# A Swin-style image kernel on one core: value products in 16 tiles, normalizations on GpSimd, joined maxima, and another order of the stages

## The chip, the core and the metric

The kernel runs on one core of a Trainium2 chip. The metric is the device time of one execution in microseconds (us). A core has TensorE (PE in the profile; PEld is its weight load), VectorE (DVE), ScalarE (ACT), GpSimd (POOL) and SyncE (SP, which here only issues DMAs). Each engine runs its own instructions in order; semaphores order them against each other. TensorE writes to PSUM, GpSimd sees only SBUF.

## The reference, cut to what matters

The input is 32 images of 56x56 tokens with 48 channels. Three blocks follow each other (t = 0, 1, 2), the first and the third with windows shifted by 3. One block is, in fp32:

```
xn  = layernorm(x)
q, k, v = xn @ w_qkv + b            # 7x7 windows, 6 heads of 8 channels
a   = softmax(q k^T / sqrt(8) + relative bias (+ mask if shifted))
x   = x + (a v) @ w_proj + b
x   = x + gelu(layernorm(x) @ w1 + b1) @ w2 + b2     # 48 -> 192 -> 48
```

## The kernel before

**Tiling.** A step is one strip of 7 image rows of two images: 392 tokens (8 windows of 49) of each, channels on the partitions, image 0 in partitions 0 to 47 and image 1 in 64 to 111. There are 128 steps per block and 384 in all. Inside a step the 8 windows are split twice: `wh` is the left or right half of the strip (4 windows each), `half` is the first or second two windows of such a half. So a step has four quarters (half, wh). The 6 heads are split in two partition halves (`hh`).

**Stages.** A software pipeline is written out by hand. In each iteration every engine runs one list of stages, and each stage belongs to a step that lies 0 to 6 behind the newest (s0 is the newest, s5 is five older). `sweep` writes 7 iterations out, loops over bodies of 40 iterations per block, and writes the rest out. The stages of one step are:

- layernorm 1: `center1` (PE), `square1` (ACT), `var1` (PE), `log_var1` and `inverse_std1` (ACT), `normal1` (x times 1/std, into window order);
- attention: `query_key` (PE), `evac_k`, `evac_q` (DVE, PSUM to SBUF with bias), `spread_k` (POOL, K by head), `value` (PE), `evac_va`, `evac_vb` (DVE), `scores` per half (PE), `add_bias` per quarter (DVE), `maxima` per quarter (DVE), `less_maximum` per quarter (POOL, subtracts the maximum in place), `turn_scores` per quarter (PE transposes), `exponentials` per quarter (ACT), `sums` and `attend` (PE), `log_sums`, `inverse_sums` (ACT), `normal_o` (DVE), `project` (PE), `residual1` (DVE);
- layernorm 2 and MLP: `center2`, `square2`, `var2`, `log_var2`, `inverse_std2`, `normal2`, `up` and `up_c` (PE, 192 hidden channels in two parts), `hidden_ab` and `hidden_c` (ACT, gelu), `down_ab`, `down_c` (PE), `residual2` (DVE).

**What sets the order.** Nothing is scheduled by a tool when it runs: the order is that of the `iteration` function of each engine. PSUM has four pairs of banks (`pS` 0-1, `pS` 2-3, `pA`, `pB`), and `HOME` gives each stage's output a pair. A PE stage may overwrite a pair only when the engine that reads the earlier contents has finished, which is what the waits ahead of each stage in PE's `iteration` say. `scores` uses both pairs of `pS`. ScalarE needs another function table for gelu than for Exp and Ln: `hidden_c` brings the first table load of a step, and `normal_table` behind `hidden_ab` loads the other back. Squares run with either.

**Names and lines of the trace.** L1052 value, L1064 scores, L1076 turn_scores, L1088 attend, L1100 sums, L1110 project, L1006 center1 (from xin) and center2 (from x), L1014 var1 (into pS) and var2 (into pA), L1131 up, L1142 up_c, L1037 query_key, L1152 down_ab, L1162 down_c; L762 add_bias, L775 maxima, L801 evac_va and evac_vb, L828 normal1, L864 normal2; L463 less_maximum, L449 spread_k; L520 square, L558 exponentials, L575 hidden_ab, L582 hidden_c with its table load, L585 normal_table. An fp32 product appears as two weight-load and two matmul records.

ScalarE's order around the change and TensorE's wait ahead of turn(1,1) are:

```
hidden_c(s5); square1(s0); hidden_ab(s5); normal_table(); exponentials(s3, 1, 1) ...      # ACT
pe.wait_ge(hAB_done, gv(s5, 1, 1)); turn_scores(s3, 1, 1)                                 # PE
```

Of the kernel before, what the change touches and what calls it, by code (L numbers as in the profile page):

```python
# [10 lines left out]
D = C // HEADS  # L11
# [65 lines left out]
def build(nc, A, out):  # L77
# [3 lines left out]
    with ctx:  # L81
# [110 lines left out]
        HOME = dict(ctr1=0, var1=1, qk=1, value=3, attend=0, sums=1, project=2, ctr2=0, var2=2, up=3, upc=2, down=2, turn00=3, turn01=1, turn10=2, turn11=3)  # L192
# [4 lines left out]
        def strided(ap, dims):  # L197
# [34 lines left out]
        bias_done, mx_done, sub_done, turn_mm, exp_done = (  # L232
            [[sem(f"{n}{h}{wh}") for wh in range(2)] for h in range(2)]
            for n in ("bias_done", "mx_done", "sub_done", "turn_mm", "exp_done"))
# [193 lines left out]
        def _(pool):  # L428
# [28 lines left out]
            def less_maximum(j, half, wh):  # L457
                b = j.mod(2)
                w = J * wh + 2 * half
                pool.wait_ge(mx_done[half][wh], gv(j, 1, 1))  # L460
                s = strided(S[:, b, w, 0, 0, 0:1], [[KEYS, 4 * HP], [1, N]])
                m = strided(mx[:, b, w, 0, 0:1], [[1, 4 * HP], [0, N]])
                pool.tensor_tensor(s, s, m, ALU.subtract).then_inc(sub_done[half][wh], 1)  # L463

            def iteration(s0, s1, s2, s3, s4, s5, s6):
                if s1:
                    spread_k(s1, 1)
                if s0:
                    spread_k(s0, 0)
                if s1:  # L470
                    less_maximum(s1, 0, 1)
                if s1:
                    less_maximum(s1, 1, 0)
                if s1:
                    less_maximum(s1, 1, 1)
                if s1:
                    less_maximum(s1, 0, 0)
# [4 lines left out]
        def _(act):  # L482
# [104 lines left out]
            def iteration(s0, s1, s2, s3, s4, s5, s6):  # L587
                if s5:
                    hidden_c(s5)
                if s0:  # L590
                    square1(s0)
                if s5:
                    hidden_ab(s5)
                    normal_table()
                if s3:
                    exponentials(s3, 1, 1)
                if s0:
                    log_var1(s0)
                if s4:
                    square2(s4)  # L600
                if s0:
                    inverse_std1(s0)
                if s3:
                    exponentials(s3, 0, 0)
                if s4:
                    log_var2(s4)
                if s4:
                    inverse_std2(s4)
                if s3:
                    log_sums(s3)  # L610
                if s3:
                    inverse_sums(s3)
                if s2:
                    exponentials(s2, 1, 0)
                if s2:
                    exponentials(s2, 0, 1)
# [18 lines left out]
        def _(dve):  # L635
# [131 lines left out]
            def maxima(j, half, wh):  # L767
                b = j.mod(2)
                w = J * wh + 2 * half
                dve.wait_ge(bias_done[half][wh], gv(j, 1, 1))  # L770
                if not j.before(2):
                    dve.wait_ge(sub_done[half][wh], gv(j, 1, -1))
                s = strided(S[:, b, w, 0, 0, 0:1], [[KEYS, 4 * HP], [1, N]])
                m = strided(mx[:, b, w, 0, 0:1], [[1, 4 * HP]])
                dve.tensor_reduce(m, s, AX.X, ALU.max).then_inc(mx_done[half][wh], 1)  # L775
# [18 lines left out]
            def evac_v(j, hh):  # L794
# [21 lines left out]

            def normal1(j):

                t, s = j.t, PH[j.t]["shift"]
                dve.wait_ge(rs1_done, gv(j, 1, 1))  # L820
                if not j.before(1):
                    dve.wait_ge(q_mm, gv(j, 1, 0))
                    dve.wait_ge(v_mm, gv(j, 1, 0))

                def windows(p0, n, j0, c0, w):

                    src = [[WIN, n], [W, WIN], [1, w]]
                    return dve.tensor_tensor(  # L828
                        strided(xn1[:, p0, 0, j0:j0 + 1], [[N, n], [WIN, WIN], [1, w]]),
                        strided(xin[:, j.mod(XB), c0:c0 + 1], src), strided(rs1[:, c0:c0 + 1], src), ALU.mult)  # L830

                if s:
                    windows(0, P - 1, 0, s, WIN)
                    windows(P - 1, 1, 0, W - WIN + s, WIN - s)
                    ins = windows(P - 1, 1, WIN - s, 0, s)
                else:
                    ins = windows(0, P, 0, 0, WIN)
                ins.then_inc(xn1_done, 1)
# [20 lines left out]
            def normal2(j):  # L859
                dve.wait_ge(rs2_done, gv(j, 1, 1))  # L860
                if not j.before(1):
                    dve.wait_ge(up_mm, gv(j, 1, 0))
                    dve.wait_ge(upc_mm, gv(j, 1, 0))
                dve.tensor_tensor(xn2[:, :], x1[:, j.mod(2)].rearrange("p r c -> p (r c)"), rs2[:, :], ALU.mult)\  # L864
                   .then_inc(xn2_done, 1)

# [11 lines left out]
            def iteration(s0, s1, s2, s3, s4, s5, s6):  # L878
                if s4:
                    normal_o(s4)  # L880
                if s1:
                    evac_k(s1)
                if s1:
                    evac_q(s1)
                if s4:
                    residual1(s4)
                if s2:
                    add_bias(s2, 1, 1)
                if s2:
                    add_bias(s2, 1, 0)  # L890
                if s2:
                    maxima(s2, 1, 1)
                if s2:
                    maxima(s2, 1, 0)
                if s5:
                    residual2(s5)
                if s1:
                    add_bias(s1, 0, 1)
                if s2:
                    maxima(s2, 0, 0)  # L900
                if s1:
                    add_bias(s1, 0, 0)
                if s4:
                    normal2(s4)
                if s1:
                    evac_va(s1)
                if s0:
                    normal1(s0)
                if s1:
                    maxima(s1, 0, 1)  # L910
                if s1:
                    evac_vb(s1)
# [19 lines left out]
        def _(pe):  # L932
# [108 lines left out]
            def value(j):  # L1041
# [28 lines left out]
            def turn_scores(j, half, wh):  # L1070
                to = home(f"turn{half}{wh}")
                pe.wait_ge(sub_done[half][wh], gv(j, 1, 1))
# [93 lines left out]
            LATEST = [(0, 0)]  # L1166

            def iteration(s0, s1, s2, s3, s4, s5, s6):
                if s5:
                    if s2:  # L1170
                        pe.wait_ge(v_done, gv(s2, 1, 1))
                    elif s4:
                        pe.wait_ge(exp_done[0][0], gv(s4, 1, 1))
# [3 lines left out]
                if s0:  # L1177
                    if s4:
                        pe.wait_ge(oT_done, gv(s4, 1, 1))
                    elif s2:  # L1180
                        pe.wait_ge(bias_done[0][0], gv(s2, 1, 1))
                    elif s5:
                        pe.wait_ge(sq2_done, gv(s5, 1, 1))
                    elif s3:
                        pe.wait_ge(bias_done[1][0], gv(s3, 1, 1))
                    elif s1:
                        pe.wait_ge(sq1_done, gv(s1, 1, 1))
                    center1(s0)
                if s4:
                    if s5:  # L1190
                        pe.wait_ge(hC_done, gv(s5, 1, 1))
                    elif s3:
                        pe.wait_ge(exp_done[1][0], gv(s3, 1, 1))
                    elif s6:
                        pe.wait_ge(x2_done, gv(s6, 1, 1))
                    project(s4)
                if s2:
                    if s0:
                        pe.wait_ge(sq1_done, gv(s0, 1, 1))
                    elif s4:  # L1200
                        pe.wait_ge(oT_done, gv(s4, 1, 1))
                    elif s2:
                        pe.wait_ge(bias_done[0][0], gv(s2, 1, 1))
                    elif s5:
                        pe.wait_ge(sq2_done, gv(s5, 1, 1))
                    elif s3:
                        pe.wait_ge(bias_done[1][0], gv(s3, 1, 1))
                    if s1:
                        pe.wait_ge(q_done, gv(s1, 1, 1))
                    elif s3:  # L1210
                        pe.wait_ge(exp_done[0][1], gv(s3, 1, 1))
                    elif s4:
                        pe.wait_ge(lo_done, gv(s4, 1, 1))
# [211 lines left out]
```

## Time and profile before

| what | value |
|---|---|
| runs shown | 5856.6, 5840.4, 5848.9 us; median 5848.9 us |
| profiled execution | 5841.8 us, span 5840.0 us |
| mean granted TensorE clock | 0.960 of full speed |
| TensorE matmul busy | 96% of the span |
| VectorE, ScalarE, GpSimd busy | 83%, 69%, 49% |

The span goes from the first to the last instruction. In a timeline, a row gives the start in us from the span's start, the time to the end of the group, the engine, the line, the operation and tiles, and how many records are merged; a bracket gives idle time ahead of it and what released it. Matmuls are pipelined, so consecutive stages overlap at their ends: the length of a stage is read from its start to the start of the next. "issue" as a releaser means that the engine waited for nothing that the profile shows.

### The profile page before, as it was taken

To read this page: it belongs to the slowest core of one execution; us is meant where nothing else is said; L and a number is where in the kernel's file an instruction comes from. 1 tells how busy PE (TensorE), PEld (TensorE's weight loads), DVE (VectorE), ACT (ScalarE), POOL (GpSimd) and SP (SyncE) were. 2 spreads that over 40 slices of the span, in tenths; PEclk is the share of its full clock that TensorE was granted. 3 is DMA by queue.
4 is the path that set the end of the run, shared out by engine and by line. 5 is a ranking of instruction groups with operands and counts; after the bars stand their busy time and mean duration, and the time that the engine had idled before them with its cause. 6 is when DMAs were issued, how large, how long until landed. Compare 5 with 4: busy or idle time off the path is not lost.

```text
span 5840.0 us, 273732 instructions
## 1 busy us (share of the span) xinstructions
PE 5586.6 (96%) x114818; PEld 3833.3 (66%) x114818; DVE 4841.7 (83%) x7753; ACT 4010.4 (69%) x6155; POOL 2875.1 (49%) x2457
## 2 busy tenths in 40 slices
PE   6799999999999999999999999999999999999987
PEld 3566666666666666666666666666666666666655
DVE  6688888888888888888888788888887888888864
ACT  0277777777777777777777677777776777777760
POOL 4355545555555555554545455555554554455530
PEclk7699999999999999999999999999999999999985
DMA  7311111111111111111111111111111111111118
GB/s 231 97 28 27 30 25 30 28 29 28 28 29 27 30 27 27 30 27 28 30 27 29 26 30 27 29 28 30 27 29 26 29 28 27 28 27 30 28 40 266
DMA packets 288522, 240.35 MB, mean 41 GB/s; under 512 B 43576, under 2 KB 282906, under 8 KB 287002
## 3 DMA queue, kind: packets, MB, share of 16 engines
q1 hardware_dynamic: 246802, 179.90, 11.9%
q8 instruction: 942, 15.43, 1.2%
q0 software_dynamic: 8192, 22.49, 1.2%
q10 hardware_dynamic: 32282, 20.03, 1.1%
q14 instruction: 304, 2.49, 0.1%
HBM read 112.93 MB, written 109.36 MB: 38 GB/s over the span
## 4 chain that ended last, share of the span: by engine, by line
PE 93%; DMA 3%; issue 3%; DVE 1%; ACTq 0%; ACT 0%; SPq 0%; POOL 0%; DVEq 0%
PE pB L1076 10%; PE pS L1100 10%; PE pS L1088 10%; PE pS L1064 9%; PE pA L1110 6%; PE pA L1152 5%; PE pA L1076 5%; PE pB L1052 5%; PE pS L1076 5%; PE pS L1006 4%; PE pS L1037 4%; PE pB L1131 4%; PE pS L1014 3%; PE pA L1014 3%; PE pA L1142 3%
## 5 line engine op out<-in xcount | busy, mean ns | idle before, releaser
L463 POOL TENSOR_TENSOR S<-S,mx 113x588 f32<-113x588 f32 x1536 | 1803.5, 1185 | 1183.0 <-DVE mx L775 1182.8
L449 POOL TENSOR_TENSOR Kbd<-KT,headmask 128x588 f32<-128x588 f32 x768 | 1018.5, 1326 | 1476.1 <-DVE KT L784 1468.7
L762 DVE TENSOR_TENSOR S<-pS,bias 113x588 f32<-113x588 f32 x1536 | 1145.3, 767 | 357.8 <-PE pS L1064 344.6
L775 DVE TENSOR_REDUCE mx<-S 113x12 f32<-113x588 f32 x1536 | 1126.9, 754 | 0.0
L520 ACT ACTIVATE sq<-pS 112x392 f32<-112x392 f32 x768 | 378.4, 493 | 518.5 <-PE pS L1006 518.2
L1076 PE MATMUL pB<-ident,S 113*113 113x113 f32 x4608 | 651.7, 278 | 0.1
L1100 PE MATMUL pS<-E,keyones 113*32 113x392 f32 x4608 | 626.6, 517 | 26.2 <-issue 26.2
L1076 PEld LDWEIGHTS pB<-ident,S 113*113 113x113 f32 x4608 | 519.1, 180 | 196.1 <-issue 196.1
L1088 PE MATMUL pS<-E,V 113*32 113x98 f32 x18432 | 597.3, 249 | 0.0
L1064 PE MATMUL pS<-Kbd,Qt 24*49 24x147 f32 x24576 | 585.8, 294 | 6.9 <-issue 2.9
L1064 PEld LDWEIGHTS pS<-Kbd,Qt 24*49 24x49 f32 x24576 | 372.5, 118 | 307.9 <-issue 266.4
L562 ACT ACTIVATE lo<-pS 96x392 f32<-96x392 f32 x384 | 189.2, 493 | 537.5 <-PE pS L1100 537.5
L1088 PEld LDWEIGHTS pS<-E,V 113*32 113x32 f32 x18432 | 513.2, 109 | 42.7 <-issue 2.2
L558 ACT ACTIVATE E<-pB 113x588 f32<-113x588 f32 x768 | 507.3, 661 | 28.9 <-PE pB L1076 17.1
L582 ACT ACT_TABLE_LOAD x384 | 492.7, 1283 | 25.5 <-PE pA L1142 10.8
L585 ACT ACT_TABLE_LOAD x384 | 492.7, 1283 | 7.0
L814 DVE TENSOR_TENSOR oT<-pS,rb 96x784 f32<-96x784 f32 x384 | 372.7, 970 | 140.4 <-issue 118.8
L851 DVE SCALAR_TENSOR_TENSOR x<-pA,cols,xin 112x371 f32<-112x371 f32 (+2 forms) x640 | 272.3, 459 | 260.7 <-PE pA L1110 260.7
L828 DVE TENSOR_TENSOR xn<-xin,rs 112x343 f32<-112x343 f32 (+2 forms) x896 | 437.1, 533 | 6.3 <-ACT rs L531 6.3
L1076 PEld LDWEIGHTS pA<-ident,S 113*113 113x113 f32 x2304 | 266.8, 184 | 260.2 <-issue 260.2
L801 DVE COPY V<-pB 49x384 f32<-49x384 f32 x768 | 422.7, 550 | 14.8 <-PE pB L1052 2.5
L1052 PEld LDWEIGHTS pB<-wv,xn 48*49 48x49 f32 x24576 | 375.8, 123 | 80.0 <-issue 69.2
(133 smaller groups left out, 9329.7 us busy)
## 6 DMA issues: line engine op xcount, KB each, us to landing
xin<-xT SPq DMA_DIRECT2D x384, 98.0 KB, 2.1
xT<-xout SPq DMA_DIRECT2D x384, 98.0 KB, 1.9
xin<-xT SPq DMA_DIRECT2D x384, 73.5 KB, 2.6
xT<-xout SPq DMA_DIRECT2D x384, 73.5 KB, 1.9
xT<-cm POOLq DMA_DIRECT2D x128, 171.5 KB, 4.0
cm<-xT SPq DMA_DIRECT2D x128, 171.5 KB, 3.5
tm<-in_x SPq DMA_DIRECT2D x128, 147.0 KB
out<-tm ACTq DMA_DIRECT2D x128, 147.0 KB
```

Source lines behind the costliest of these rows:

```text
L449: return pool.tensor_tensor(y, x, m, ALU.mult)
L463: pool.tensor_tensor(s, s, m, ALU.subtract).then_inc(sub_done[half][wh], 1)
L558: act.activation(e, s, ACT.Exp).then_inc(exp_done[half][wh], 1)
L582: act.activation(hC[:, :, :], home("upc")[:, :, 0:HT], gelu, bias=b1c[:, t, 1:2]).then_inc(hC_done, 1)
L585: act.preload_act_table_set("natural_log_exp_and_others")
L762: dve.tensor_tensor(strided(S[:, b, w, 0, 0, 0:1], [[KEYS, 2], [2 * KEYS, 2 * HP], [1, N]]), strided(pS[0:M2, 2 * wh, 0:1], [[512, 2], [N, ...
L775: dve.tensor_reduce(m, s, AX.X, ALU.max).then_inc(mx_done[half][wh], 1)
L1052: last = mm(to[HI * hh:HI * hh + N, i, HC * w:HC * (w + 1)], x, wv[r:r + C, t, HC * hh:HC * (hh + 1)], start=True, stop=True)
L1064: last = mm(pS[HI * i:HI * i + N, q, WN * kk:WN * (kk + 1)].rearrange("p (h n) -> p h n", n=N), Qt[32 * q:32 * q + HC, j.mod(4), k, i, :], ...
L1076: last = pe.transpose(to[0:M2, n // 4, 128 * (n % 4):128 * (n % 4) + M2], strided(S[:, j.mod(2), w, h, 0, 0:1], [[1, M2]]), ident[0:M2, 0:M2])
L1088: last = mm(to[32 * h:32 * h + VW, w // 4, 128 * (w % 4):128 * (w % 4) + 2 * N].rearrange("p (i n) -> p i n", i=2), V[:, j.mod(4), w, h, : ...
L1100: last = mm(to[32 * h:32 * h + VW, 0, 0:TOK].rearrange("p (w n) -> p w n", n=N), keyones[:, i, :], strided(E[:, j.mod(2), 0, h, i, 0:1], [ ...
```

## The change

Five edits are made together.

1. `value` makes 16 products per step with 48 moving columns (both head halves) in place of 32 with 24, and puts window half `wh` in partition half `wh` of PSUM. `evac_v` copies accordingly, four copies of 49x192 in place of two of 49x384.
2. `normal1` and `normal2` move from VectorE to GpSimd, word for word.
3. `maxima` and `less_maximum` handle one half (two quarters) in one instruction, so two of each per step.
4. `HOME` gives the stages other PSUM pairs.
5. All four engines get another order of stages, and TensorE other waits ahead of them.

The core of the diff, with the new orders written as lists:

```diff
-HOME = dict(ctr1=0, var1=1, qk=1, value=3, attend=0, sums=1, project=2, ctr2=0, var2=2, up=3, upc=2, down=2, turn00=3, turn01=1, turn10=2, turn11=3)
+HOME = dict(ctr1=2, var1=3, qk=2, value=1, attend=2, sums=2, project=3, ctr2=0, var2=3, up=0, upc=1, down=3, turn00=1, turn01=0, turn10=3, turn11=2)
 # value
-for w in range(P):
+for k in range(J):
     for i in range(2):
         r = HI * i
-        x = strided(xn1[r:r + C, w, 0, 0:1], [[1, N]])
-        for hh in range(2):
-            last = mm(to[HI * hh:HI * hh + N, i, HC * w:HC * (w + 1)], x,
-                      wv[r:r + C, t, HC * hh:HC * (hh + 1)], start=True, stop=True)
+        for wh in range(2):
+            x = strided(xn1[r:r + C, J * wh + k, 0, 0:1], [[1, N]])
+            last = mm(strided(to[HI * wh:HI * wh + N, i, HC * k:HC * k + 1], [[J * HC, 2], [1, HC]]), x,
+                      wv[r:r + C, t, :].rearrange("p (a n) -> p a n", a=2), start=True, stop=True)
 # evac_v
-src = strided(home("value")[r:r + N, 0, 0:1], [[512, 2], [D, P * HP], [1, D]])
-dst = strided(V[r:r + N, j.mod(4), 0, 0, o:o + 1], [[2 * D, 2], [VW, P * HP], [1, D]])
-return dve.tensor_copy(dst, src)
+for wh in range(2):
+    at = HI * wh
+    src = strided(home("value")[at:at + N, 0, J * HC * hh:J * HC * hh + 1], [[512, 2], [D, J * HP], [1, D]])
+    dst = strided(V[r:r + N, j.mod(4), J * wh, 0, o:o + 1], [[2 * D, 2], [VW, J * HP], [1, D]])
+    last = dve.tensor_copy(dst, src)
+return last
 # less_maximum (maxima likewise)
-s = strided(S[:, b, w, 0, 0, 0:1], [[KEYS, 4 * HP], [1, N]])
-m = strided(mx[:, b, w, 0, 0:1], [[1, 4 * HP], [0, N]])
-pool.tensor_tensor(s, s, m, ALU.subtract).then_inc(sub_done[half][wh], 1)
+s = strided(S[:, b, w, 0, 0, 0:1], [[J * 2 * HP * KEYS, 2], [KEYS, 4 * HP], [1, N]])
+m = strided(mx[:, b, w, 0, 0:1], [[J * 2 * HP, 2], [1, 4 * HP], [0, N]])
+pool.tensor_tensor(s, s, m, ALU.subtract).then_inc(sub_done[half], 1)
```

```
PE before:  up(s5) center1(s0) project(s4) scores(s2,1) turn(s3,1,1) down_ab(s5) var1(s0) center2(s4) down_c(s5)
            turn(s3,0,0) scores(s1,0) var2(s4) value(s1) sums(s3) turn(s2,1,0) turn(s2,0,1) attend(s3) up_c(s4) query_key(s0)
PE after:   up(s5) center1(s0) project(s4) scores(s1,0) turn(s3,1,1) turn(s2,1,0) center2(s4) value(s1) var1(s0)
            sums(s3) var2(s4) scores(s1,1) attend(s3) turn(s1,0,0) turn(s1,0,1) query_key(s0) down_ab(s5) down_c(s5) up_c(s4)
ACT before: hidden_c(s5) square1(s0) hidden_ab(s5) normal_table exp(s3,1,1) log_var1(s0) square2(s4) inverse_std1(s0)
            exp(s3,0,0) log_var2(s4) inverse_std2(s4) log_sums(s3) inverse_sums(s3) exp(s2,1,0) exp(s2,0,1)
ACT after:  exp(s2,0,0) exp(s2,0,1) hidden_c(s5) hidden_ab(s5) normal_table square1(s0) exp(s3,1,1) exp(s2,1,0)
            log_var1(s0) square2(s4) inverse_std1(s0) log_sums(s3) log_var2(s4) inverse_std2(s4) inverse_sums(s3)
DVE after:  maxima(s1,0) evac_va(s1) evac_vb(s1) add_bias(s1,1,1) add_bias(s1,1,0) normal_o(s3) maxima(s1,1)
            evac_k(s0) evac_q(s0) residual2(s5) residual1(s3) add_bias(s0,0,0) add_bias(s0,0,1)
POOL after: less_maximum(s2,0) normal1(s1) normal2(s5) spread_k(s1,0) less_maximum(s2,1) spread_k(s1,1)
```

Two of TensorE's new waits in the steady state, which the prediction speaks of:

```diff
 if s3:
+    if s0:
+        pe.wait_ge(sq1_done, gv(s0, 1, 1))
...
     turn_scores(s3, 1, 1)
 if s0:
+    if s2:
+        pe.wait_ge(exp_done[1][0], gv(s2, 1, 1))
...
     var1(s0)
```

## Rows read from the trace of the kernel before

**Rows 1.** The page: busy us (share) xinstructions of each engine; the chain by engine.

```profile
PE 5586.6 (96%) x114818; PEld 3833.3 (66%) x114818; DVE 4841.7 (83%) x7753; ACT 4010.4 (69%) x6155; POOL 2875.1 (49%) x2457
...
PE 93%; DMA 3%; issue 3%; DVE 1%; ACTq 0%; ACT 0%; SPq 0%; POOL 0%; DVEq 0%
```

**Rows 2.** Timeline of TensorE, one step and a later stop: start, us, stage.

```profile
3000.18 0.56 PE L1014 MATMUL pA<-sq,ones 48*64 48x196 f32 x8
3000.56 0.89 PE L1052 MATMUL pB<-wv,xn 48*49 48x24 f32 x64
3001.38 1.54 PE L1100 MATMUL pS<-E,keyones 113*32 113x392 f32 x12
...
3005.85 0.56 PE L1142 MATMUL pA<-xn,w 48*64 48x196 f32 x8
...
3006.90 0.84 PE L1131 MATMUL pB<-xn,w 48*64 48x392 f32 x8
3007.55 0.51 PE L1006 MATMUL pS<-xin,center 48*64 48x196 f32 x8
3007.99 0.90 PE L1110 MATMUL pA<-oT,wp 96*64 96x392 f32 x4
3008.88 0.75 PE L1064 MATMUL pS<-Kbd,Qt 24*49 24x147 f32 x32
3009.58 0.83 PE L1076 MATMUL pB<-ident,S 113*113 113x113 f32 x6
3010.34 0.88 PE L1152 MATMUL pA<-hAB,w2ab 128*64 128x196 f32 x8
3011.15 0.56 PE L1014 MATMUL pS<-sq,ones 48*64 48x196 f32 x8
3011.53 0.51 PE L1006 MATMUL pS<-x,center 48*64 48x196 f32 x8
3011.87 0.51 PE L1162 MATMUL pA<-hC,w2c 64*64 64x196 f32 x8
3012.31 0.85 PE L1076 MATMUL pB<-ident,S 113*113 113x113 f32 x6
...
3013.76 0.56 PE L1014 MATMUL pA<-sq,ones 48*64 48x196 f32 x8
...
3016.75 0.29 PE L1052 MATMUL pB<-wv,xn 48*49 48x24 f32 x8 [1.81 <-issue]
```

**Rows 3.** Waits, 1000 to 5000 us: us in total, times, longest.

```profile
ACT lo L562 <- PE pS L1100: 393.2, 283, 4.7
...
PE pB L1052 <- issue: 43.4, 59, 2.1
```

**Rows 4.** Timeline of ScalarE in the same step.

```profile
3008.13 0.50 ACT L520 ACTIVATE sq<-pS 112x392 f32<-112x392 f32 x1 [1.07 <-PE pS L1006]
3008.53 0.91 ACT L575 ACTIVATE hAB<-pB,b1c 128x784 f32<-128x784 f32 x1
3009.45 1.28 ACT L585 ACT_TABLE_LOAD   x1
3010.74 0.66 ACT L558 ACTIVATE E<-pB 113x588 f32<-113x588 f32 x1
```

**Rows 5.** The page's groups on GpSimd and VectorE: busy us, mean ns | idle before.

```profile
L463 POOL TENSOR_TENSOR S<-S,mx 113x588 f32<-113x588 f32 x1536 | 1803.5, 1185 | 1183.0 <-DVE mx L775 1182.8
...
L762 DVE TENSOR_TENSOR S<-pS,bias 113x588 f32<-113x588 f32 x1536 | 1145.3, 767 | 357.8 <-PE pS L1064 344.6
L775 DVE TENSOR_REDUCE mx<-S 113x12 f32<-113x588 f32 x1536 | 1126.9, 754 | 0.0
...
L828 DVE TENSOR_TENSOR xn<-xin,rs 112x343 f32<-112x343 f32 (+2 forms) x896 | 437.1, 533 | 6.3 <-ACT rs L531 6.3
...
L801 DVE COPY V<-pB 49x384 f32<-49x384 f32 x768 | 422.7, 550 | 14.8 <-PE pB L1052 2.5
```

**Rows 6.** The page's group of the first table load on ScalarE.

```profile
L582 ACT ACT_TABLE_LOAD x384 | 492.7, 1283 | 25.5 <-PE pA L1142 10.8
```

More of the change, by code:

```diff
@@ new lines, in normal2 @@
+            def normal2(j):
+                pool.wait_ge(rs2_done, gv(j, 1, 1))
+                if not j.before(1):
+                    pool.wait_ge(up_mm, gv(j, 1, 0))
+                    pool.wait_ge(upc_mm, gv(j, 1, 0))
+                pool.tensor_tensor(xn2[:, :], x1[:, j.mod(2)].rearrange("p r c -> p (r c)"), rs2[:, :], ALU.mult)\
+                   .then_inc(xn2_done, 1)
+            def iteration(s0, s1, s2, s3, s4, s5, s6):
+                if s2:
+                    less_maximum(s2, 0)
+                if s1:
+                    normal1(s1)
+                if s5:
+                    normal2(s5)
+                if s1:
+                    spread_k(s1, 0)
+                if s2:
+                    less_maximum(s2, 1)
@@ L587, in iteration @@
             def iteration(s0, s1, s2, s3, s4, s5, s6):
+                if s2:
+                    exponentials(s2, 0, 0)
+                if s2:
+                    exponentials(s2, 0, 1)
                 if s5:
                     hidden_c(s5)
-                if s0:
-                    square1(s0)
                 if s5:
@@ L594, in iteration @@
                     normal_table()
+                if s0:
+                    square1(s0)
                 if s3:
                     exponentials(s3, 1, 1)
+                if s2:
+                    exponentials(s2, 1, 0)
                 if s0:
@@ L603, in iteration @@
                 if s3:
[L604 removed]
+                    log_sums(s3)
                 if s4:
@@ new lines, in iteration @@
+                if s4:
+                    if s1:
+                        pe.wait_ge(bias_done[0][0], gv(s1, 1, 1))
+                    elif s5:
+                        pe.wait_ge(hAB_done, gv(s5, 1, 1))
+                    elif s2:
+                        pe.wait_ge(exp_done[0][1], gv(s2, 1, 1))
+                    center2(s4)
+                if s1:
+                    if s1:
+                        pe.wait_ge(bias_done[0][1], gv(s1, 1, 1))
+                    elif s5:
+                        pe.wait_ge(hC_done, gv(s5, 1, 1))
+                    elif s2:
+                        pe.wait_ge(exp_done[0][0], gv(s2, 1, 1))
+                    value(s1)
@@ new lines, in iteration @@
+                if s0:
+                    if s2:
+                        pe.wait_ge(exp_done[1][0], gv(s2, 1, 1))
+                    elif s4:
+                        pe.wait_ge(x1_done, gv(s4, 1, 1))
+                    elif s6:
+                        pe.wait_ge(x2_done, gv(s6, 1, 1))
+                    elif s5:
+                        pe.wait_ge(va2_done, gv(s5, 1, 1))
+                    elif s1:
+                        pe.wait_ge(va1_done, gv(s1, 1, 1))
+                    var1(s0)
@@ new lines, in iteration @@
+                if s3:
+                    if s3:
+                        pe.wait_ge(exp_done[1][1], gv(s3, 1, 1))
+                    elif s0:
+                        pe.wait_ge(sq1_done, gv(s0, 1, 1))
+                    elif s1:
+                        pe.wait_ge(q_done, gv(s1, 1, 1))
+                    elif s4:
+                        pe.wait_ge(oT_done, gv(s4, 1, 1))
+                    sums(s3)
+                if s4:
+                    if s0:
+                        pe.wait_ge(va1_done, gv(s0, 1, 1))
+                    elif s2:
+                        pe.wait_ge(exp_done[1][0], gv(s2, 1, 1))
+                    elif s4:
+                        pe.wait_ge(x1_done, gv(s4, 1, 1))
+                    elif s6:
+                        pe.wait_ge(x2_done, gv(s6, 1, 1))
+                    elif s5:
+                        pe.wait_ge(va2_done, gv(s5, 1, 1))
+                    var2(s4)
```

402 lines of the change are left out of this document (152 added, 250 removed).

## The prediction

> **What bounds the kernel now.** I read the page first, then the timeline of TensorE over one step, then the list of waits, then the timeline of ScalarE. On the page, TensorE is busy for 5586.6 of 5840.0 us and the chain of work that ended last runs through it for 93% [rows 1]. A busy share is an average, so the timeline has to show whether TensorE waits inside a step. It doesn't: from one var2 to the next (3000.18 to 3013.76) its stages start one behind the other, and a step takes 13.58 us [rows 2]. The same list shows what disturbs this: in the next step the value stage stops for 1.81 us with "issue" as the releaser, so no other engine holds it up [rows 2]. Over 1000 to 5000 us the list of waits counts 283 steps (one logarithm of sums each), 4000/283 = 14.13 us per step, 0.55 us more than the undisturbed step; the value stage is where the idle time of this kind is longest, 43.4 us in 59 stops [rows 3]. VectorE has 4841.7/384 = 12.6 us of work per step, GpSimd 2875.1/384 = 7.5 us [rows 1]. So the kernel is bound by the sum of TensorE's stages plus these stops, and what counts is how the change alters that sum, the stops, and the waits inside a step.
>
> **Value products.** value issues 32 products per step, 64 records, in 0.82 us [rows 2]. They run in batches of four (two row halves by two column halves). The boundary behind them costs about 0.11 us (next paragraph), so a batch takes (0.82 - 0.11)/16 = 0.044 us. Its 24 columns are few: scores streams 147 columns in 32 records and takes 0.70 us, 0.175 us per batch of eight [rows 2], so what a batch of value costs is its weight load, not its columns. The change makes 8 batches of 48 columns with the same weights. Bounds: nothing saved if columns set the pace, 0.36 us if loads do. I take 8 x 0.044 = 0.36 us saved, as 48 columns are still far below the 147.
>
> **Boundaries between stages.** The products over 48 or 64 rows (center, var, up, query_key, value, down_c) abut cheaply: center2 behind var1 takes 0.34 us, and up, with twice the columns, 0.65; 0.33 is the free pace. The first of such a group takes 0.38 (var1, 3011.15 to 3011.53), the last 0.44 (down_c; center1 too) [rows 2]. So each group costs 0.05 going in and 0.11 going out, 0.16 us. Before there are three groups: var1-center2-down_c, var2-value, and up_c-query_key-up-center1. The new order has four: center2-value-var1, var2 alone, query_key alone, and down_c-up_c-up-center1. That adds 0.16 us. The Trainium skill, in "TensorEngine Tiling (Array Packing)", Key Properties, says that changing the tiling mode drains TensorE while another tile of the same mode does not. Counted in its modes (rows by columns) there are 12 changes per step in both orders, so by that rule the 0.16 us would be nothing and TensorE's own sum below would be 13.22 us. The trace agrees that 64-row stages abut freely; I go by the rows.
>
> TensorE's own sum becomes 13.58 - 0.36 + 0.16 = 13.38 us.
>
> **The new order's waits.** turn(1,1) of step s3 now writes the PSUM pair (pA) that center1 of step s0 wrote just before, and so it waits for square1(s0). ScalarE runs square1 behind hidden_ab and the table load that follows it; before, square1 stood ahead of hidden_ab, and turn(1,1) waited for hidden_ab. From the start of up:
> - up's products take 0.84 us to their end [rows 2]; ScalarE starts 0.07 later (center1's end at 3008.06, square1's start at 3008.13 [rows 2, 4]).
> - hidden_ab 0.91, table load 1.28, square1 0.50 [rows 4].
> - TensorE starts 0.14 after ScalarE's end: hidden_ab ended at 3009.44, turn(1,1) started at 3009.58 [rows 2, 4].
>
> Sum 3.74 us. TensorE needs from up to turn(1,1) only up 0.65, center1 0.44, project 0.89 and scores 0.70, 2.68 us [rows 2]. So it waits **1.06 us in every step**. No work covers this: TensorE is in order, and behind the wait stand turn(1,0), center2, value and everything else; ScalarE's own next exponentials wait for those two turns.
>
> A second, small wait: var1 writes the pair that the exponentials (1,0) read. Behind turn(1,1), turn(1,0) starts 0.76 later, takes 0.83, then 0.07, an exponential of 0.66 and 0.14: var1 can start 2.46 us after turn(1,1) [rows 2, 4]. TensorE gets there after 0.76 + 0.76 + 0.38 + 0.36 = 2.26. It waits 0.20 us.
>
> An undisturbed step becomes 13.38 + 1.06 + 0.20 = **14.64 us**.
>
> **What is costed at nothing.** normal1 leaves VectorE (437.1/384 = 1.14 us per step [rows 5]) with normal2, but VectorE is below the step before and after. On GpSimd each is at most the 1.19 us of a 588-element operation and, by size, 0.79 [rows 5]; for a shifted image, whose three pieces have runs of at most 7 elements, no row gives a price. The cover of normal1: between var1's start and query_key stand var1 0.44, the 4.47 us that sums, two turns and attend take now, var2 0.49 and scores 0.70 [rows 2], 6.1 us; of these, 0.63 for var1 and its hop, three ScalarE instructions of at most 0.91 each [rows 4] and the hops leave over 2.5 us for normal1. Without that cover each excess is paid by query_key in full. The two subtractions of a half become one, 2 x 1.19 = 2.37 us at most [rows 5]: from scores(0) to turn(0,0) TensorE now takes 8.8 us with its waits, and two bias additions (0.77 each), a double maximum (at most 1.51), the subtraction and the hops take 6.5 [rows 2, 5]. GpSimd's total stays near 9 us of 14.6. The V copies become four of half the size: between 0.28 and 0.55 us each [rows 5]. They must end before scores(1), 2.4 us behind value; at 0.41 each they do, at 0.55 they cost about 0.1 us there. SP's queue keeps its order; its stores and loads follow residual2 and residual1 as before.
>
> **The stops.** They take 0.55 us per step. value loses 64 of its 128 instructions (products and weight loads), it no longer stands behind scores, and while TensorE waits at turn(1,1) its instructions can come in ahead. Bounds: 0 and 0.55. I take 0.15, nearer to none, since the longest stops are in the stage that is halved.
>
> **The sum.** 14.64 + 0.15 = 14.79 against 14.13 us: +0.66 us over 384 steps is +253 us. The profiled execution took 5841.8 us, 7 below the median of the runs shown; 5841.8 + 253 = 6095, and 6100 against the median.
>
> **Rivals.**
> - *The second table load doesn't stand in the chain* (faster). If it were started earlier or hidden, the chain would be 2.46 us, TensorE would not wait at turn(1,1), and 13.38 + 0.20 + 0.15 = 13.73 would give 5842 - 0.40 x 384 = 5690; without the small wait, 5610. For it: the first table load of each step does start before its gelu's input is there, with 25.5 us of idle time in 384 loads [rows 6]. Against: the second follows hidden_ab at once and the exponential follows it at once [rows 4], and square1 is put behind it in order. Decides from: 1.06 us less in the chain. 0.10.
> - *The stops stay* (slower still). They are a matter of how many instructions come per microsecond; the stage that stops may only move, to scores and attend, which now abut. 14.64 + 0.55 = 15.19 gives 5842 + 1.06 x 384 = 6250. 0.04.
> - *GpSimd sets the step*. If short runs made normal1 cost over 2.5 us, query_key would wait for it; at 3.5 us that is +1 us per step, about 6480. Against: the subtraction takes 2.0 ns per element, which would be 0.8 us for 392 [rows 5]. 0.02.
> - *The gains balance the wait*: with all stops gone and the hops a little shorter, 14.4 us, 5945; somewhat less wait still and it ends where it began. 0.02.
>
> **Chances.** The forecast, TensorE waiting about 1 us at turn(1,1) in every step, has 0.82. Its own bounds are 14.46 (no added group, no stops, hops of 0.10 instead of 0.14), 5842 + 0.33 x 384 = 5969, and 15.2 to 15.3 (all stops, 0.1 for the copies), 6250 or a little more. The range is 5960 to 6250. A measurement of this kernel can tell about 0.3%, 18 us, from no change; faster than that 0.10, within it 0.02, slower 0.88.
>
> **What would show it.** Right: a TensorE idle time of about 1 us per step ahead of turn(1,1), released by ScalarE's square (sq); a chain of waits that alternates TensorE and ScalarE, with hidden_ab, the table load and sq in it; value at 0.35 to 0.45 us; query_key and var2 longer than before; few "issue" stops in value. Wrong: TensorE still abutting through turn(1,1), or the longest waits on GpSimd's xn or S.

## The result and the profile after

The kernel after takes 6975.61 us (median of 4 runs, 6958.99 to 6981.64), the kernel before on the same chip 5845.45 us (4 runs): a ratio of 1.193, 95% interval [1.190, 1.195]. The profiled execution took 6958.99 us, 1117 us more than that of before. It is slower, as forecast, but by over four times the +253 us of the sum, and above the range's upper end of 6250.

The page of after, in the form of [rows 1]: busy us of each engine, the granted TensorE clock in 40 slices (tenths), and the chain that ended last, by engine and by line.

```profile
PE 6101.3 (88%) x102530; PEld 3914.4 (56%) x102530; DVE 4182.2 (60%) x6473; ACT 4015.9 (58%) x6155; POOL 3516.2 (51%) x2969
...
PEclk7788888888888888888888888888888888888885
...
PE 70%; ACT 17%; issue 10%; DMA 3%; DVE 1%; ACTq 1%; SPq 0%; DVEq 0%; POOL 0%
PE pA L1097 11%; PE pA L1085 9%; PE pS L1073 8%; ACT L617 7%; PE pB L1011 7%; PE pA L1073 6%; PE pB L1073 5%; ACT hAB L607 5%; PE pA L1034 5%; PE pB L1149 4%; PE pS L1061 4%; PE pS L1003 4%; PE pS L1049 3%; PE pB L1159 3%; ACT sq L552 3%
```

Two things are new. ScalarE is in the chain with 17% (the second table load L617, hidden_ab L607, the square L552), where TensorE alone held 93% [rows 1]. And TensorE is busy for 6101 us in place of 5587 although it has 11% fewer records, at a granted clock of 8 tenths in nearly every slice: the work itself has become longer. The mean granted clock is 0.854 (0.960 before).

The list of waits of after, 1000 to 5000 us (us in total, times, longest), answers to [rows 3]:

```profile
POOL Kbd L450 <- DVE KT L817: 693.8, 234, 4.8
...
ACT L614 <- PE pB L1159: 354.3, 229, 1.7
...
PE pA L1073 <- ACT sq L552: 243.8, 232, 1.1
...
PE pS L1061 <- ACT hAB L607: 183.4, 231, 1.1
```

The first row comes once per step: 4000/234 = 17.09 us per step (14.13 before). TensorE has two waits in nearly every step: 243.8/232 = 1.05 us ahead of turn(1,1) on square1, which the prediction named, and 183.4/231 = 0.79 us ahead of scores (L1061) on hidden_ab, which it did not. The row of ACT L614 tells where the second comes from: the first table load of a step waits for L1159, which is down_c.

The timeline of ScalarE in after shows it in one step (start, us, line, operation; the bracket is idle time ahead and its releaser), in place of [rows 4]:

```profile
3004.37 1.28 ACT L614 ACT_TABLE_LOAD   x1 [1.54 <-PE pB L1159]
3005.67 0.59 ACT L614 ACTIVATE hC<-pS,b1c 128x392 f32<-128x392 f32 x1
3006.15 0.91 ACT L607 ACTIVATE hAB<-pS,b1c 128x784 f32<-128x784 f32 x1
3007.07 1.28 ACT L617 ACT_TABLE_LOAD   x1
3008.37 0.50 ACT L552 ACTIVATE sq<-pA 112x392 f32<-112x392 f32 x1
```

And the timeline of TensorE in after, parts of this step and of the next, in place of [rows 2]:

```profile
3003.70 0.56 PE L1159 MATMUL pB<-hC,w2c 64*64 64x196 f32 x8
3004.08 0.51 PE L1139 MATMUL pS<-xn,w 48*64 48x196 f32 x8
3004.42 0.84 PE L1128 MATMUL pS<-xn,w 48*64 48x392 f32 x8
3005.51 0.90 PE L1107 MATMUL pB<-oT,wp 96*64 96x392 f32 x4
3007.20 0.75 PE L1061 MATMUL pS<-Kbd,Qt 24*49 24x147 f32 x32 [0.79 <-ACT hAB L607]
3009.01 0.90 PE L1073 MATMUL pA<-ident,S 113*113 113x113 f32 x6 [1.06 <-ACT sq L552]
...
3013.14 1.54 PE L1097 MATMUL pA<-E,keyones 113*32 113x392 f32 x12
...
3029.32 2.83 PE L1097 MATMUL pA<-E,keyones 113*32 113x392 f32 x12
```

down_c (L1159) stands at 3003.70 and ends at 3004.26, just ahead of up_c (L1139) and up (L1128). hidden_c writes the tile hC that this down_c of the step before reads, so it waits for it, and its table load starts only at 3004.37. ScalarE had been idle for 1.54 us by then: the load could have run in that time. hidden_c and hidden_ab are late by it, and scores, which now overwrites the PSUM pair that they read, waits until hidden_ab ends at 3007.06.

The Trainium skill, "ScalarE: Activation LUTs", "Step-by-step: what each stage is for", says that where the function's set isn't active, the compiler has placed the load right before that activation. The trace agrees: the load stands behind hidden_c's wait for down_c, with 590.0 us of idle time ahead of 384 loads in the page's groups (578.9 of them on down_c) in place of 25.5 [rows 6].

The last row is a different loss: sums (L1097) takes 2.83 us in the step at 3029 and 1.54 at 3013. The busy time by stretches (us of the stretch, then busy us and records of PE, PEld, DVE, ACT, POOL; then the granted clock, the DMA share and GB/s):

```profile
3005.50:3009.00 3.50, 1.67 (x40) 0.70 (x37) 1.58 (x3) 3.33 (x5) 2.67 (x2) 1.00 0.38 100
3009.00:3011.00 2.00, 1.99 (x15) 1.80 (x15) 1.88 (x2) 0.66 (x1) 0.00 (x0) 0.66 0.00 0
3011.00:3013.00 2.00, 2.00 (x49) 1.44 (x48) 0.35 (x1) 0.66 (x1) 1.96 (x1) 0.50 0.04 8
3013.00:3016.00 3.00, 3.00 (x65) 1.28 (x64) 1.11 (x4) 2.61 (x6) 1.35 (x2) 0.99 0.00 0
...
3029.00:3034.00 5.00, 5.00 (x60) 1.65 (x52) 1.19 (x4) 2.77 (x6) 1.90 (x2) 0.50 0.00 0
```

From 3005.5 to 3009, where both waits lie, TensorE works 1.67 of 3.5 us. Behind that the clock falls to 0.50, which is 1.2 in place of 2.4 GHz, for some 3 us here and for at least 5 us in the next step, and everything that TensorE does there takes nearly twice as long.

GpSimd and VectorE stay well below the step. Some of their groups (busy us, mean ns | idle before), against [rows 5]:

```profile
L464 POOL TENSOR_TENSOR S<-S,mx 113x1176 f32<-113x1176 f32 x768 | 1678.2, 2185 | 1141.9 <-DVE mx L808 1141.9
...
L808 DVE TENSOR_REDUCE mx<-S 113x24 f32<-113x1176 f32 x768 | 1052.9, 1371 | 45.3 <-issue 10.8
...
L836 DVE COPY V<-pS 49x192 f32<-49x192 f32 x1536 | 545.4, 355 | 524.0 <-PE pS L1049 508.2
...
L494 POOL TENSOR_TENSOR xn<-x,rs 112x392 f32<-112x392 f32 x384 | 392.8, 1023 | 421.4 <-ACT rs L563 421.4
```

### The profile page after: what moved, and what is told of

It reads as the page before. It is cut to its first block, busy times and chain, and to the rows that moved or that the text cites. A ratio compares the mean times of both kernels' runs of the same rounds, so it can differ in the third digit from the quotient of the medians.

```text
span 6957.2 us, 247646 instructions
## 1 busy us (share of the span) xinstructions
PE 6101.3 (88%) x102530; PEld 3914.4 (56%) x102530; DVE 4182.2 (60%) x6473; ACT 4015.9 (58%) x6155; POOL 3516.2 (51%) x2969
## 4 chain that ended last, share of the span: by engine, by line
PE 70%; ACT 17%; issue 10%; DMA 3%; DVE 1%; ACTq 1%; SPq 0%; DVEq 0%; POOL 0%
PE pA L1097 11%; PE pA L1085 9%; PE pS L1073 8%; ACT L617 7%; PE pB L1011 7%; PE pA L1073 6%; PE pB L1073 5%; ACT hAB L607 5%; PE pA L1034 5%; PE pB L1149 4%; PE pS L1061 4%; PE pS L1003 4%; PE pS L1049 3%; PE pB L1159 3%; ACT sq L552 3%
## 5 line engine op out<-in xcount | busy, mean ns | idle before, releaser
L464 POOL TENSOR_TENSOR S<-S,mx 113x1176 f32<-113x1176 f32 x768 | 1678.2, 2185 | 1141.9 <-DVE mx L808 1141.9
L808 DVE TENSOR_REDUCE mx<-S 113x24 f32<-113x1176 f32 x768 | 1052.9, 1371 | 45.3 <-issue 10.8
L1061 PE MATMUL pS<-Kbd,Qt 24*49 24x147 f32 x24576 | 603.0, 302 | 298.9 <-ACT hAB L607 296.7
L836 DVE COPY V<-pS 49x192 f32<-49x192 f32 x1536 | 545.4, 355 | 524.0 <-PE pS L1049 508.2
L614 ACT ACT_TABLE_LOAD x384 | 492.7, 1283 | 590.0 <-PE pB L1159 578.9
L1097 PE MATMUL pA<-E,keyones 113*32 113x392 f32 x4608 | 791.6, 647 | 2.2 <-ACT E L590 2.2
L1061 PEld LDWEIGHTS pS<-Kbd,Qt 24*49 24x49 f32 x24576 | 384.3, 123 | 699.4 <-issue 699.3
L477 POOL TENSOR_TENSOR xn<-xin,rs 112x343 f32<-112x343 f32 (+2 forms) x896 | 496.6, 579 | 448.1 <-ACT rs L563 435.0
L1085 PE MATMUL pA<-E,V 113*32 113x98 f32 x18432 | 632.4, 258 | 0.2 <-ACT lo L594 0.2
L1085 PEld LDWEIGHTS pA<-E,V 113*32 113x32 f32 x18432 | 544.6, 114 | 90.1 <-issue 90.1
L1073 PE MATMUL pS<-ident,S 113*113 113x113 f32 x4608 | 556.5, 271 | 2.0 <-DVE S L794 2.0
L1011 PE MATMUL pB<-sq,ones 48*64 48x196 f32 x6144 | 546.1, 435 | 1.9 <-issue 1.2
L1073 PEld LDWEIGHTS pS<-ident,S 113*113 113x113 f32 x4608 | 487.8, 179 | 63.6 <-issue 11.2
```

Source lines behind the costliest of these rows:

```text
L477: return pool.tensor_tensor(strided(xn1[:, p0, 0, j0:j0 + 1], [[N, n], [WIN, WIN], [1, w]]), strided(xin[:, j.mod(XB), c0:c0 + 1], src), s ...
L836: last = dve.tensor_copy(dst, src)
L1011: last = mm(to[HI * i:HI * i + HI, half, 0:HT], ones[r:r + C, r:r + HI], x[r:r + C, i, :], start=True, stop=True)
L1061: last = mm(pS[HI * i:HI * i + N, q, WN * kk:WN * (kk + 1)].rearrange("p (h n) -> p h n", n=N), Qt[32 * q:32 * q + HC, j.mod(4), k, i, :], ...
L1073: last = pe.transpose(to[0:M2, n // 4, 128 * (n % 4):128 * (n % 4) + M2], strided(S[:, j.mod(2), w, h, 0, 0:1], [[1, M2]]), ident[0:M2, 0:M2])
L1085: last = mm(to[32 * h:32 * h + VW, w // 4, 128 * (w % 4):128 * (w % 4) + 2 * N].rearrange("p (i n) -> p i n", i=2), V[:, j.mod(4), w, h, : ...
```

## The experiments

My theory after this reading: two waits of one cause each (the first table load behind down_c; square1 behind the second table load) cost 1.85 us per step, and the idle time of both together lowers TensorE's clock, which costs about as much again. The rivals: the clock falls by itself or through one of the waits alone, or the lost time lies in the moved parts (normalizations, joined subtraction, copies) rather than in the waits.

### The table load ahead of hidden_c's waits

The gelu table is loaded by an instruction of its own, so hidden_c brings no load any more.

```diff
 if s2:
     exponentials(s2, 0, 1)
 if s5:
+    gelu_table(s5)
     hidden_c(s5)
```

> The changed kernel, with the gelu table loaded by an instruction of its own right behind the two exponentials, ahead of hidden_c's waits; nothing else is moved. Theory (the first table load waits for the previous step's down_c, which now ends a step, and scores(0) pays 0.79 us for it; TensorE's idle time also lowers its clock): the 0.79 us ahead of scores(0) go, the 1.06 us ahead of turn(1,1) stay, an undisturbed step takes about 14.3 us; if the clock then stays at its upper level the time is about 5842 + 0.15 x 384 = 5900 us, if half of the loss to the clock stays, about 6280 us. Rival (the low clock is a matter of the new order's stages, not of the waits): the granted clock stays near 0.85 and the time near 6600 us.

Measured: 5976.36 us (5968.94 to 5977.91), before 5814.11 on this chip, ratio 1.027 [1.024, 1.030]. One edit on ScalarE gives back some 970 us, each kernel set against the one before on its own chip (1130 over it, now 162). Its span and granted clock, from the list of cores:

```profile
core 0: 5976.1 us, clock 0.965
```

The one wait of TensorE for ScalarE that its list of waits still has, 1000 to 5000 us:

```profile
PE pA L1078 <- ACT sq L552: 287.2, 272, 1.2
```

And the timeline of its ScalarE around the two loads:

```profile
3005.74 1.28 ACT L617 ACT_TABLE_LOAD   x1
3007.55 0.59 ACT L614 ACTIVATE hC<-pS,b1c 128x392 f32<-128x392 f32 x1 [0.54 <-PE pS L1144]
3008.21 0.91 ACT L607 ACTIVATE hAB<-pS,b1c 128x784 f32<-128x784 f32 x1
3009.15 1.28 ACT L621 ACT_TABLE_LOAD   x1
3010.44 0.50 ACT L552 ACTIVATE sq<-pA 112x392 f32<-112x392 f32 x1
```

The load now follows the exponentials at once, and hidden_c waits for its true input, up_c (L1144). The wait of scores is gone from the list, the wait ahead of turn(1,1) stays at 287.2/272 = 1.06 us, and the clock is back at 0.965. This is the kernel that the prediction described: it forecast 253 us over before, this one is 162 over before on its chip.

### square1 ahead of the second table load

The other cause alone is taken away.

```diff
     hidden_ab(s5)
-    normal_table()
 if s0:
     square1(s0)
+if s5:
+    normal_table()
```

> The changed kernel, with square1 moved between hidden_ab and the load of the other table; nothing else is moved. Theory: square1 ends 1.28 us earlier, the 1.06 us ahead of turn(1,1) go, the 0.79 us ahead of scores(0) stay, an undisturbed step takes about 14.0 us; with the clock at its upper level about 5790 us, with half of the loss to the clock about 6180 us. Rival (clock bound to the new order): granted clock near 0.85 and about 6500 us.

Measured: 5884.33 us (5882.15 to 5886.89), ratio 1.012 [1.009, 1.014], clock 0.964. The list of waits has the other one alone:

```profile
PE pS L1062 <- ACT hAB L607: 219.9, 277, 1.1
```

219.9/277 = 0.79 us per step; nothing is left ahead of turn(1,1). Either edit alone brings the clock back, so neither wait lowers it by itself.

### Both

Both diffs above in one kernel.

> Both of these edits in the changed kernel. Theory: TensorE waits for neither of the two, a step is TensorE's own sum of 13.2 us plus about 0.2 us of stops, the granted clock is back at 0.96 or more, and the time is about 5842 - 0.73 x 384 = 5560 us, faster than both kernels. Rival (clock bound to the new order): the waits go but the clock stays near 0.87 and the time is about 6300 us. Second rival (the next wait is close behind, as for var1 on the exponentials or for scores(1) on the V copies): 13.6 us or more per step, 5640 us or more.

Measured: 5583.22 us (5582.54 to 5586.74), ratio 0.960 [0.958, 0.963], clock 0.964: faster than both kernels. Its list of waits, 1000 to 5000 us, gives 4000/297 = 13.47 us per step:

```profile
POOL Kbd L450 <- DVE KT L823: 733.2, 297, 3.2
```

TensorE shows no idle time through the step. Rows of its timeline, and one of ScalarE's, that the next section uses:

```profile
3001.14 0.85 PE L1079 MATMUL pA<-ident,S 113*113 113x113 f32 x6
3001.83 0.76 PE L1079 MATMUL pB<-ident,S 113*113 113x113 f32 x6
3002.51 0.56 PE L1009 MATMUL pS<-x,center 48*64 48x196 f32 x8
3002.90 0.58 PE L1055 MATMUL pS<-wv,xn 48*49 48x48 f32 x32
3003.43 0.56 PE L1017 MATMUL pB<-sq,ones 48*64 48x196 f32 x8
3003.92 1.54 PE L1103 MATMUL pA<-E,keyones 113*32 113x392 f32 x12
...
3002.62 0.66 ACT L590 ACTIVATE E<-pB 113x588 f32<-113x588 f32 x1
```

So the two waits, with the clock that fell behind them, were the whole of the loss; what else the change holds is a gain of 4%. The next experiments ask whose gain that is, and whether one long wait lowers the clock as two do.

### One long wait

The kernel of the first experiment (wait on square1 only) with an added ScalarE operation whose output nothing reads, so that this one wait becomes about as long as the two of after together.

```diff
+    act.activation(scr[:, :], strided(bias[:, 0, 0, 0, 0:1], [[1, 784]]), ACT.Square)
     square1(s0)
```

> The kernel of the first experiment (gelu table ahead of its waits, so only the 1.06 us ahead of turn(1,1) are left), with an extra ScalarE operation of 784 elements ahead of square1 whose output nothing reads. Both theories: the wait ahead of turn(1,1) becomes about 1.95 us, in one piece, and an undisturbed step about 15.25 us. Theory (what lowers the clock in the changed kernel is how much of a short stretch TensorE is idle, 1.85 us there, however it is cut up): granted clock near 0.85 and about 7000 us. Rival (it takes the two waits close behind each other, or the first one): granted clock 0.95 or more and about 6330 us.

Measured: 6977.81 us (6967.08 to 6983.8), before 5826.6 on this chip, ratio 1.197 [1.193, 1.201]. Its span and granted clock:

```profile
core 0: 6965.2 us, clock 0.849
```

Its turn(1,1) in the timeline of TensorE, two steps:

```profile
3003.94 0.82 PE L1080 MATMUL pA<-ident,S 113*113 113x113 f32 x6 [1.80 <-ACT sq L553]
...
3019.18 0.93 PE L1080 MATMUL pA<-ident,S 113*113 113x113 f32 x6 [1.80 <-ACT sq L553]
```

The wait grew from 1.06 to 1.80 us, by 0.74, which is 284 us in 384 steps; the time grew by 1001, of which 12 is the difference of the kernels before on the two chips. The other 705 us, 1.84 us per step, came with the clock, which fell from 0.965 to 0.849. So one wait is enough if it is long enough; the fall doesn't need two. The runs show four points: 0.79 and 1.06 us per step leave the clock, 1.80 in one piece and 1.85 in two lower it. Nothing between them was tried.

The trace of before shows the same at a stop that waits for no engine. Behind the stop of 1.81 us in [rows 2], at 3016.75, these two turns follow:

```profile
3018.59 1.48 PE L1076 MATMUL pA<-ident,S 113*113 113x113 f32 x6
3019.87 1.35 PE L1076 MATMUL pS<-ident,S 113*113 113x113 f32 x6
```

They take 1.28 and 1.27 us from start to start, in place of 0.76 and 0.75, and the granted clock is 0.50 from 3018.6 to 3021.1. Between 1000 and 5000 us, 15 of the 19 stops of 1.4 to 2.2 us have such a stretch behind them.

### The value products alone

The kernel before with edit 1 only (16 products, four copies), old order.

```diff
-for w in range(P):
+for k in range(J):
...
-        for hh in range(2):
+        for wh in range(2):
...
-return dve.tensor_copy(dst, src)
+    last = dve.tensor_copy(dst, src)
+return last
```

> The kernel before with the value products in 16 tiles and the V copies to match, and nothing else of the change. Theory: value falls from 0.82 to about 0.46 us, and the stops in it fall with its instructions from 0.55 to 0.1 to 0.3 us per step: 13.22 + 0.2 = 13.4 us, about 5842 - 0.7 x 384 = 5570 us; with the stops unchanged 5842 - 0.36 x 384 = 5700 us. Rival (48 columns in two runs cost what two times 24 did, or the copies hold up scores): no gain, 5840 us.

Measured: 5720.58 us (5720.05 to 5724.91), ratio 0.984 [0.981, 0.987]. The timeline of its TensorE at the value stage:

```profile
3003.16 0.54 PE L1055 MATMUL pB<-wv,xn 48*49 48x48 f32 x32
3003.88 1.54 PE L1103 MATMUL pS<-E,keyones 113*32 113x392 f32 x12 [0.17 <-DVE S L762]
```

From value's start to the start of sums it takes 0.71 us at the median of 371 steps (0.82 before), and 0.73 at the mean (1.05 before): the stops of this stage are gone with half its instructions. Sums now comes early enough to wait 0.17 us for VectorE's bias addition. Further on, center1 starts 0.84 us behind up at the mean, 0.67 before: in most steps it starts 0.15 us behind the end of VectorE's normal_o, whose engine now has four copies of 353 ns for two of 550. The value stage itself is 0.33 us shorter at the mean; 0.24 us per step reach the end (93.5/384).

### The normalizations

First with the value products, then alone, each in the old order. Both functions move to GpSimd word for word:

```diff
 # POOL's iteration
+if s4:
+    normal2(s4)
+if s0:
+    normal1(s0)
...
 # DVE's iteration
-if s4:
-    normal2(s4)
...
-if s0:
-    normal1(s0)
```

> The kernel before with the value products in 16 tiles and with both normalizations on GpSimd, in the old order. Theory (with value alone VectorE's chain became the limit: center1 starts 0.146 us behind normal_o's end in most steps, and sums waits 0.17 us for a bias addition): without its 2.2 us of normalizations VectorE is out of the way, a step is TensorE's 13.3 us plus about 0.2 us of stops, about 5600 us, as fast as the repaired new order. Rival (the rest is stops, not VectorE): 5720 us, as with value alone.

Measured: 5655.18 us (5652.26 to 5655.59), ratio 0.970 [0.967, 0.973]. VectorE is busy for 4176.6 us, 4879.7 with the value products alone, and center1 starts 0.67 us behind up at the mean again. That is 65 us better than the value products alone, or 78 us when the 12 us between the kernels before on the two chips are taken off, and between the two numbers expected. What is left of VectorE is the bias addition: sums still waits 0.17 us for it, 44.3 us in 258 waits from 1000 to 5000 us.

> The kernel before with both normalizations on GpSimd and nothing else. Theory (VectorE did not limit the kernel before): no change, 5814 us within 0.3%. Rival (VectorE's 12.6 us of a 13.58 us step did hold TensorE up at times): 20 to 100 us faster.

Measured: 5814.45 us (10 runs, 5801.48 to 5833.39), ratio 0.997 [0.995, 1.000]: 12 us at the medians, half a per cent at most by the interval. With the old value stage taking work off VectorE gives next to nothing; behind the new one it gives some 78 us.

### The old value products in the new order

The kernel with both edits, with value and its copies as they were before.

```diff
-for k in range(J):
+for w in range(P):
...
-        for wh in range(2):
+        for hh in range(2):
```

> The new order with both repairs of ScalarE (the third experiment), but value and the V copies as before the change, 32 products. Theory: value takes 0.71 us in place of 0.53, and the stops grow again with its instructions: 5583 + 70 = 5650 us with the stops as they are, up to 5770 us with 0.3 us more of them per step. Rival (the new order alone makes value's price vanish): 5583 us.

Measured: 5777.48 us (5773.36 to 5788.05), ratio 0.991 [0.988, 0.994]. The 16 tiles are worth 5777.5 - 5583.2 = 194 us in the new order, 182 us without the 12 us between the chips, which is 0.47 us per step and about the upper end expected. The timeline of TensorE in this kernel, where the eight records of var1 (L1014) stand behind value:

```profile
3002.31 0.92 PE L1052 MATMUL pS<-wv,xn 48*49 48x24 f32 x63
...
3003.07 0.52 PE L1014 MATMUL pB<-sq,ones 48*64 48x196 f32 x4
3004.41 0.55 PE L1014 MATMUL pB<-sq,ones 48*64 48x196 f32 x3 [0.81 <-issue]
```

TensorE stops for 0.81 us in the middle of var1, with "issue" as the releaser. From value's start to the start of sums it takes 1.28 us at the median and 1.44 at the mean of 371 steps; with 16 tiles 1.02 and 1.04. That is 0.40 of the 0.47 us; the rest is spread over the stages after. So the stops come with value's many short instructions: they stand in or right behind that stage in either order, and go when the instructions are halved. What holds the instructions up in a stop, no run shows.

Of the 231 us between before and the kernel with both edits, the value products alone give 93.5 and the normalizations behind them some 78. The last 59 us belong to the joined maxima and subtraction, the PSUM pairs and the order together; these were not tried one by one.

## Why the prediction was right and wrong

**The wait at turn(1,1): right.** Forecast 1.06 us in every step from the chain hidden_ab, table load, square1; measured 1.05 in after and 1.06 with the other wait removed. In the first experiment the chain has the terms of the working: hidden_ab 0.91, load 1.28, square 0.50.

**"What is costed at nothing": wrong, the first step that failed.** Its list names the normalizations, the subtraction, the copies and SP's queue, and leaves out the move of down_c. The working knew that the first table load starts ahead of its gelu's input [rows 6], and took that as a property of the load. It was one of the order: before, down_c stood at 3011.87 and the next up_c, a step of 13.58 us after 3005.85, would stand at 3019.43, 7.6 us later [rows 2], so hidden_c's wait for it had long been met. The new order puts down_c immediately ahead of up_c, and with that the load of 1.28 us comes onto the path. The chain of the working lets hidden_ab start 0.07 us behind up's end; in after, up ends at 3005.26 and hidden_ab starts at 3006.15, 0.89 behind it. Each stage that was moved should have been asked who waits for its end: for down_c that is hidden_c. It cost 0.79 us per step, 384 x 0.79 = 303 us at full clock; the first experiment shows that it goes when the load doesn't wait.

**The clock: wrong, the second step that failed.** The sum 14.64 + 0.15 adds idle time and leaves all durations as they were at full clock. For the one wait of the forecast this was right (clock 0.965 in the first experiment). With the missed wait beside it, it wasn't. Per step in after: TensorE's own work 13.28, waits 0.79 + 1.06, stops 0.19 (both from the kernel with both edits, next points) make 15.32; measured 17.09. The missing 1.77 us, 680 us in all, is put down to work done at the lower clock. Two numbers bear this out: the long-wait run, where only the wait was changed, has 1.84 for the same, and the granted clock of after, 0.87 at the mean from 1000 to 5000 us, allows at most 0.13 x 17.09 = 2.2 us. A sign of it stood in the trace of before, right behind the last row of [rows 2]: the two turns shown with the long-wait run, which take 1.28 and 1.27 us behind a stop of 1.81. The Trainium skill, "TensorE: Matmul & The Clock Gate", "A second HAM failure mode: psum-queue depth-cycling", says that short idle stretches between groups of matmuls, if there are enough of them, make the clock swing between its two levels. The trace agrees: 1.00, 0.50 and 0.99 within one step.

The balance against the measured +1117 us, with the clock's term as the remainder: 0.79 + 1.06 = 1.85 us of waits, 710 us; the clock, 1.77, 680 us; TensorE's own stages, the wait at var1 included, 13.28 - 13.58 = -0.30, -115 us; stops, 0.19 - 0.55 = -0.36, -138 us. The sum is 1137.

**TensorE's own sum: 0.24 us too high.** Forecast 13.38, and 13.58 with the wait at var1; measured 13.28 with both edits (sum of the median distances between stage starts, some 370 steps), which holds 0.14 of that wait, so 13.14 without it. With 0.06 for the smaller wait, this is the 0.30 us by which the first experiment stays under the forecast step: 4000/276 = 14.49 us against 14.79.
- Value: right. The 32 records start within 0.34 us with the value products alone and 0.38 with both edits, where 64 took 0.69 (medians), so a batch costs 0.044 to 0.048 us, as taken; the saving is 0.32 to 0.36.
- Groups of 64-row stages: forecast +0.16, measured +0.22. var1 and var2 end their group or stand alone (0.38 to 0.49 each), query_key too (0.66 to 0.82), center2 0.33 to 0.39; down_c, up_c and value's exit give back 0.06, 0.05 and 0.11.
- The four turns: not priced, since they were taken as unchanged. They take 0.78 + 0.76 + 0.75 + 0.76 = 3.05 us before and 1.37 + 0.69 + 0.69 = 2.75 after, -0.31. Rows of before tell where it comes from:

```profile
3002.98 0.49 ACT L562 ACTIVATE lo<-pS 96x392 f32<-96x392 f32 x1 [1.02 <-PE pS L1100]
3003.62 0.82 PE L1076 MATMUL pS<-ident,S 113*113 113x113 f32 x6
```

Before, two turns already stood behind each other, but the second, turn(0,1), started 0.15 us behind the end of the logarithm of sums, in nine of ten steps, and so waited for it. That pair took 0.76 + 0.75 = 1.51; a pair takes 1.37 in the new order, 0.14 less. The other two stood alone, 0.76 + 0.78 = 1.54, and as a pair they take 0.17 less. No run changed the order of the turns by itself.

- The rest, project and scores, gives 0.04.

The groups of 64-row stages cost 0.22 and the turns, in two groups instead of three, give 0.17 back. By the rule of the Trainium skill, "TensorEngine Tiling (Array Packing)", "Key Properties", with as many changes of mode in both orders as the prediction counted, the boundaries would have cost nothing; the trace agrees for the sum of the two, +0.05, and not for either alone.

**The wait at var1 (0.20): right, and hidden.** The list of waits has no row for it, but in the kernel with both edits the exponential (1,0) ends at 3003.28 (3002.62 + 0.66) and var1 starts at 3003.43. At the median of 379 steps var1 starts 0.14 us behind this end, nearly all within 0.001: the step from ScalarE to TensorE that the working has at 0.14. It shows no idle time because value's last products count as busy until 3003.48. From value's start to var1's start it is 0.53 us, of which value's 32 records need some 0.39 (an estimate from their 0.38 to the last start), so the wait is about 0.14.

**The stops: right.** 0.15 forecast, 13.47 - 13.28 = 0.19 measured; the reason given, value's halved instructions, is what the last experiment shows. The 0.55 before were not idle time alone: TensorE stands idle for 76.4 of 4000 us, 0.27 per step, and the lower clock behind the long stops (0.988 at the mean) costs up to 0.16 more.

**GpSimd and VectorE: right.** normal2 takes 1.02 us on GpSimd, normal1 1.10 unshifted and 0.99 + 0.25 + 0.24 = 1.47 in three pieces when shifted; the cover was over 2.5 us and no wait for xn1 stands on TensorE. The joined subtraction takes 2.19 (at most 2.37 forecast), a copy 0.355 (0.41 taken).

**The rivals.** None came. The second table load does stand in the chain; the stops went; GpSimd sets nothing; the gains don't balance the waits, and are worth 4% once these are taken away. What came was outside the list: a second wait of the kind forecast, and its effect on the clock.

## What to carry to other kernels

When a stage is moved, list who waits for its end, and price that engine's next instructions from there: a table load that an activation brings along stands behind every wait of this activation, and an explicit load ahead of the waits was worth some 970 us here, the clock included. Waits in a TensorE-bound step aren't additive: 0.8 or 1.1 us per step cost what they are, 1.8 us cost about twice that, since part of the work behind ran at half the clock; so look at the granted clock before comparing durations, and price the forecast's idle time with that possibility. A part that is worth next to nothing alone (the normalizations, ratio 0.997) can be worth some 78 us behind another that makes its engine the limit. A list of waits shows idle time only: a stage that starts a fixed 0.14 us behind another engine's end in every step waits for it, whether a row says so or not.

## What was not expected of the hardware

- The clock: 1.80 us of idle time per step, or 0.79 and 1.06 one after the other, bring TensorE's mean granted clock down to 0.849 and 0.854; 0.79 or 1.06 alone leave it at 0.964 and 0.965.
- GpSimd's spread_k (588 elements) takes 1326 ns at the mean before and 1167 in every run whose normalizations are on GpSimd, the one with nothing else changed among them. The mean before is of two kinds: 376 that run beside VectorE's normal1 and normal2 take 1491 ns at the median, as in the row below, and 369 beside evac_q and residual1 take 1166.

```profile
3003.02 1.49 POOL L449 TENSOR_TENSOR Kbd<-KT,headmask 128x588 f32<-128x588 f32 x1
```

- Two turns of six transposes each take 1.37 us one behind the other, when nothing holds the second; a turn that stands alone takes 0.76 or 0.78.
